# Table of the next block's matmuls: five instead of seven in the eighth step, eight in three later steps, seven in the last

### Which function is being tuned?

```python
u = einsum('btd,bdr->btr', x, a2)
mid = gelu(einsum('btd,dl->btl', x, base_down) + einsum('btr,blr->btl', u, b2))
v = einsum('blr,btl->btr', b1, mid)
x1 = x + (x + einsum('btl,kl->btk', mid, base_up) + einsum('bkr,btr->btk', a1, v))
xW = einsum('ntd,dg->ntg', x1, Wx) + b
def step(carry, xw_t):
    prev_h, prev_c = carry
    a = xw_t + prev_h @ Wh                     # 512 -> 2048
    i, f, o, g = sigmoid, sigmoid, sigmoid, tanh of the four quarters of a
    next_c = f * prev_c + i * g
    next_h = o * tanh(next_c)
    return (next_h, next_c), next_h
out = x1 + hs                                  # hs: next_h of all 512 tokens
```

### What does the change do?

The table of units per step is another one; nothing else is edited. Counted from one, the eighth step takes 5 units instead of 7, the tenth, eleventh and twelfth take 8 instead of 7, and the sixteenth takes 7 instead of 8. The ninth and the thirteenth to fifteenth keep 7. Each of the pieces wx0 to wx7 is finished in the same step as before (ninth to sixteenth). The transposes of the tokens ahead stay in the eighth step.

```diff
 UNITS = (("u", 4), ("mid", 20), ("v", 4), ("x1", 20)) + tuple((f"wx{i}", 8) for i in range(2 * GATES))
-SLOT_SIZES = (6, 6, 6, 6, 8, 8, 8, 7, 7, 7, 7, 7, 7, 7, 7, 8)
+SLOT_SIZES = (6, 6, 6, 6, 8, 8, 8, 5, 7, 8, 8, 8, 7, 7, 7, 7)
 MATMULS = [(unit, i) for unit, size in UNITS for i in range(size)]
 SLOT = [MATMULS[sum(SLOT_SIZES[:k]):sum(SLOT_SIZES[:k + 1])] for k in range(BT)]
```

### What does the profiler show before the change?

How to read it: one execution, slowest core, us unless ns; L and a number is a source line. 1 busy time by engine, 2 the same in 40 slices (tenths; PEclk the granted TensorE clock), 3 DMA queues, 4 the chain that set the end, 5 groups by cost and what they waited for, 6 DMA issues and landing times.

```text
span 2535.7 us, 168631 instructions
## 1 busy us (share of the span) xinstructions
PE 2354.6 (93%) x78753; PEld 2086.4 (82%) x78753; DVE 1879.4 (74%) x8102; ACT 563.3 (22%) x2178; POOL 36.7 (1%) x20
## 2 busy tenths in 40 slices
PE   4699999999999999999999999999999999999997
PEld 2388888888888888888888888888888888888886
DVE  2167777777777777777777777777777777777776
ACT  3112222222222222222222222222222222222221
POOL 3100000000000000000000000000000000000000
PEclk8899999999999999999999999999999999999999
DMA  9800000000000000000000000000000000000000
GB/s 378 347 9 13 13 6 11 13 13 13 13 12 5 13 13 13 13 13 10 8 13 13 13 13 13 8 10 13 13 13 13 12 6 12 13 13 13 9 8 7
DMA packets 30629, 72.88 MB, mean 29 GB/s; under 512 B 10756, under 2 KB 10976, under 8 KB 28904
## 3 DMA queue, kind: packets, MB, share of 16 engines
q1 hardware_dynamic: 25176, 51.18, 6.1%
q10 hardware_dynamic: 4496, 10.65, 1.1%
q0 software_dynamic: 256, 0.26, 0.0%
HBM read 53.67 MB, written 8.39 MB: 24 GB/s over the span
## 4 chain that ended last, share of the span: by engine, by line
PE 71%; DVE 23%; DMA 3%; issue 2%; SPq 0%; ACT 0%; DVEq 0%
PE ps_rec L518 57%; DVE xw L691 7%; PE ps_turn L442 5%; DVE w_sb L696 5%; PE ps_prep L442 5%; DMA w_sb<-in_L_cond_W_dram 3%; DVE w_sb L703 3%; DVE h_sb L718 3%; DVE gates L708 2%; DVE h_sb L713 2%; PE ps_y L442 2%; DVE h_sb L722 1%; PE ps_ada L442 1%; PE ps_ada L499 1%; PE ps_ada L492 1%
## 5 line engine op out<-in xcount | busy, mean ns | idle before, releaser
L518 PE MATMUL ps_rec<-wh_parts,h_sb 128*32 128x256 bf16 x49152 | 1461.3, 273 | 114.2 <-DVE h_sb L722 109.4
L518 PEld LDWEIGHTS ps_rec<-wh_parts,h_sb 128*32 128x32 bf16 x49152 | 1225.2, 97 | 336.1 <-DVE h_sb L722 278.7
L691 DVE STREAM_TRANSPOSE xw<-ps_rec 128x256 f32<-128x256 f32 x1024 | 469.0, 458 | 306.4 <-PE ps_rec L518 273.1
L358 ACT ACTIVATE gates<-w_sb 128x64 f32<-128x64 f32 x1024 | 263.3, 257 | 1348.5 <-DVE w_sb L696 1289.7
L442 PE MATMUL ps_prep<-pool_region,wx_sb 128*32 128x128 f32 x16384 | 497.1, 273 | 0.6 <-DVE pool_region L677 0.3
L442 PEld LDWEIGHTS ps_prep<-pool_region,wx_sb 128*32 128x32 f32 x16384 | 450.7, 110 | 2.2 <-DVE xw L685 0.9
L696 DVE TENSOR_REDUCE w_sb<-xw 128x64 f32<-128x256 f32 x1024 | 426.9, 417 | 17.6
L361 ACT ACTIVATE w_sb<-gates 128x16 f32<-128x16 f32 x1024 | 221.4, 216 | 515.9 <-DVE gates L708 515.9
L713 DVE SCALAR_TENSOR_TENSOR h_sb<-gates,w_sb 128x16 f32<-128x16 f32 x1024 | 197.9, 193 | 144.4 <-ACT w_sb L361 144.4
L718 DVE TENSOR_TENSOR h_sb<-h_sb 128x16 f32<-128x16 f32 x1024 | 197.1, 193 | 34.9
L722 DVE TENSOR_TENSOR h_sb<-h_sb 128x16 f32<-128x16 f32 x1024 | 190.6, 186 | 17.4
(11 more groups left out here) (90 smaller groups left out, 599.5 us busy)
## 6 DMA issues: line engine op xcount, KB each, us to landing
w_sb<-in_L_cond_W_dram SPq DMA_DIRECT2D x16, 2048.0 KB, 21.6
out_dram<-w_sb SPq DMA_DIRECT2D x256, 32.0 KB, 2.3
x_sb<-in_x_dram SPq DMA_DIRECT2D x248, 32.0 KB, 2.5
xw<-in_L_cond_Wh_dram ACTq DMA_DIRECT2D x4, 1024.0 KB, 11.2
wx_sb<-in_L_cond_Wx_dram ACTq DMA_DIRECT2D x4, 1024.0 KB, 12.2
pool_region<-in_L_cond_W_dram SPq DMA_DIRECT2D x1, 1024.0 KB, 6.8
wx_sb<-in_L_cond_base_up_dram ACTq DMA_DIRECT2D x1, 1024.0 KB, 19.6
down_sb<-in_L_cond_base_down_dram ACTq DMA_DIRECT2D x1, 1024.0 KB, 14.5
```

The costliest lines, as they stand in the source:

```text
L358: nc.scalar.activation(gates[nh][:, 0:GATES * HG], inputs[nh], ACT.Tanh, scale=0.5).then_inc(gates_done[nh], 1)
L518: last = nc_mm(ps_rec[nh][GROUP * j:GROUP * j + GROUP, 0:GATES * HU], h_bits[:, c, :, 1], rhs[:, :, u0:u0 + HU], start=(first and w == 0), ...
L691: nc.vector.transpose(xw[par][:, nh, :, :, s:s + LEAD], ps_rec[nh][:, 0:GATES * HU]).then_inc(turn_done[nh], 1)
```

### How fast was the old version?

| | before |
|---|---|
| time, median of 3 runs (lowest to highest) | 2539.84 us (2538.05 to 2545.3) |
| the profiled execution's own time; its span | 2537.48 us; 2535.7 us |
| granted TensorE clock, mean | 0.99 |
| TensorE matmul busy | 2354.6 us (93%) |
| VectorE busy | 1879.4 us (74%) |
| ScalarE busy | 563.3 us (22%) |
| chain that ended last, by engine | PE 71%, DVE 23%, DMA 3%, issue 2% |
| one recurrence matmul, line 518, x49152 | 273 ns mean |
| one addition of the bias to a piece, line 685, x256 | 604 ns mean |

### Did it help?

New time over old: 0.9979, so close to no change.

| | before | after |
|---|---|---|
| time, median of 21 runs (lowest to highest) | 2539.48 us (2536.04 to 2545.43) | 2533.93 us (2529.28 to 2540.35) |
| ratio after / before, 95% interval | | 0.9979 (0.9971 to 0.9987) |
| span of the profiled execution | 2535.7 us | 2529.6 us |
| start of the first, start of the last recurrence step | 142.77, 2521.97 us | 140.70, 2515.89 us |
| eighth and ninth step together, median of 30 blocks | 9.49 us | 9.29 us |

The change makes the kernel 0.21% faster, 5.3 us by the ratio (3.3 to 7.4). The last three rows go by the starts of the steps' recurrence matmuls, as the chain of waits has them. A block is 16 steps.

The account below looks back on a forecast made before the run. The recurrence's loop (TensorE's matmuls, then VectorE) bounds ordinary steps at 4.63 to 4.64 us; only the eighth overruns. Saving 30 x (0.22 - 0.015), about 6.2 us, from 2539.8 gives 2533.6 us, range 2530.8 to 2537.2.

Parts of the forecast that it names:

- The loop sets an ordinary step, at 4.63 to 4.64 us.: Ordinary step: TensorE's recurrence matmuls, about 2.89 us, then VectorE's work until h's first half is complete; 4.63 to 4.64 us.
- An overrun of 0.34 us costs only 0.22, since the next step gives part of it back.: Eighth step needs 4.98 us of TensorE, 0.34 over the loop; eighth and ninth take 9.50 us against 9.28.
- The forecast sum: Gain over 30 blocks with transposes: 30 x (0.22 - 0.015), about 6.2 us off 2539.8, giving 2533.6 us, 0.24% less.
- Five units bring the step under the loop.: Eighth step with five units needs 2.86 + 1.09 + 0.59 = 4.54 us of TensorE, under 4.64, so 0.22 us goes.
- Three more steps of eight units cost 0.015 us a block together.: Tenth to twelfth steps become like the seventh, stay at 4.64 to 4.65 us and give back 0.005 us each.
- The strongest way to be slower: Eight units not quite fitting in three successive steps, 0.1 us over each: 9 us lost against 6.6 gained, ending at 2542 us.
- The sixteenth step's lighter load brings nothing.: Sixteenth step, eight units to seven: it already fitted under the loop, so the lighter load gains nothing.

Follow-up runs that it names:

- second trace of the changed kernel: The changed kernel run once more, unedited, beside the kernel before on one chip: 2531.73 us against 2538.04, ratio 0.9974 (0.9965 to 0.9983).
- four further traces: Traces of six units, eights alone, transposes a step later and the change again; first recurrence step at 142.50 us for the last, 146.02, 142.38 and 142.10 for the others.

### Why was the prediction right?

**The main cause.** The eighth step of each block held seven units of the next block's matmuls and the transposes of the tokens ahead, 4.97 us of TensorE by the chain of waits, while the loop of the recurrence lets an ordinary step take 4.64; the change takes two units out of it. Eighth and ninth step together fell from 9.49 to 9.29 us in the median of 30 blocks, and a second trace of the changed kernel has 9.29 again: 30 x 0.2 = 6 us, with 5.3 us measured by the ratio 0.9979 (0.9971 to 0.9987). With one unit taken out of that step and none of the steps from the ninth to the fourteenth touched, the kernel took 2531.91 us beside 2531.73 for the whole change and 2538.04 for the kernel before. With seven units left in it and only the later steps re-dealt, it took 2539.36 us. With the transposes moved into the ninth step, the overrun went there with them (4.97 us, and 4.64 for the eighth) and the kernel took 2536.61 us, a ratio of 0.9994 (0.9985 to 1.0003).

**The loop sets an ordinary step, at 4.63 to 4.64 us.** Held. With the change the eighth step joined the ordinary ones, at 4.64 us, and VectorE's last part of the first half of h ends the wait ahead of the ninth. The prediction calls what follows the recurrence VectorE's work on the second half; by the chain's rows it is both: the second half's transpose, gate inputs and products (lines 691, 696 and 703), with the cell and h of the first half between them.

**An overrun of 0.34 us costs only 0.22, since the next step gives part of it back.** The price held, the split of it only in part. With six units in the eighth step the chain has 4.75 us for it and 4.53 for the next, and the two cost 9.28 us, nothing over two ordinary ones. But the prediction added up rows whose last, the transposes, ends by a model: the next recurrence's first matmul starts 0.07 us before that end (at 1372.45 against 1372.52 us in a block with six units). By the matmuls' starts the overrun before the change was 0.26 to 0.27 us, of which the next step gave back 0.05. That is TensorE's pause for the second half of h in mid-recurrence, which a late step does not have (its 96 matmuls take 2.81 instead of 2.86 us). The forecast sum took the price over both steps, where 0.34 x 30 would have been 10 us, beyond the interval of the measured ratio. The price, 9.50 - 9.28 = 0.22 us, came from one block; the median of all is 0.21.

**Five units bring the step under the loop.** True, but more than was needed: the prediction set the goal at the loop's 4.64 us, where a sum of rows of 4.76 us is already free (0.07 us of it is the modelled end, 0.05 the pause). Six units gave the same time as five, 2531.91 and 2531.73 us.

**Three more steps of eight units cost 0.015 us a block together.** The size is not far off: the tenth to twelfth step together took 13.929 us on average before, 13.937 in the second trace of the changed kernel and 13.950 in the first, which has a stall in them (below). The strongest way to be slower, 0.1 us over in each of the three, did not come: alone these steps took 4.64 to 4.65 us and the kernel 1.0004 of the time before.

**The sixteenth step's lighter load brings nothing.** Held: 4.64 us before and after.

**What the sum did not hold.** The forecast 6.2 us is 0.24%, the first measurement 0.21% and the second 0.26% (0.9974, 0.9965 to 0.9983). The spans of the first traces, one before and one after, differ by 6.1 us, and that this agrees with the forecast is chance: 2.07 us of it lay ahead of the first step, where the starts of four further traces scatter by 3.9 us, and the steps themselves gained 4.0. The 2 us missing in that trace are isolated stalls of TensorE, of which the prediction said nothing (below); the second trace has hardly any, and gained 6.2 us in the steps. Whether stalls also set the first measurement's 5.3 us below 6.2 is not shown, and its interval (3.3 to 7.4 us) holds both.

### What carries over to other kernels?

When filler work is dealt to the steps of a loop, compare each step's sum on the filling engine with the loop's period, and treat the one step over it; the others have nothing to give. Price an overrun over two steps and not one: a wait inside the next step, for an input that is now early, takes back what it can, so a small overrun is free and only the rest is paid. Read the overrun from starts and not from a sum of rows with modelled ends: here 0.12 us by the rows were 0.04 to 0.05 by the starts. An experiment that halves the relief (here one unit instead of two) tells that threshold from a proportional price in one run, and may show a smaller edit that is as good.

### What did the runs show of the hardware?

TensorE stalls now and then, in these traces mostly for a quarter to half a microsecond, with nothing in the trace that it waits for. The weight loads of the changed kernel's first trace, in the twelfth and thirteenth step of one block, from the timeline:

```profile
1083.70 1.36 PEld L518 LDWEIGHTS ps_rec<-wh_parts,h_sb 128*32 128x32 bf16 x49 [0.31 <-DVE h_sb L722]
1085.32 1.21 PEld L518 LDWEIGHTS ps_rec<-wh_parts,h_sb 128*32 128x32 bf16 x47 [0.26 <-issue]
...
1088.59 0.44 PEld L518 LDWEIGHTS ps_rec<-wh_parts,h_sb 128*32 128x32 bf16 x17 [0.30 <-DVE h_sb L722]
1089.34 0.67 PEld L518 LDWEIGHTS ps_rec<-wh_parts,h_sb 128*32 128x32 bf16 x28 [0.32 <-issue]
```

0.26 and 0.32 us are lost in the middle of a recurrence, at a granted clock of 1.00, and this block is 0.50 us longer than 16 steps of 4.643. Three of the 31 blocks of this trace are 0.50 to 0.68 us too long. The kernel before had one such block, 0.3 us beyond its usual excess; there the stall, of 0.32 us, fell into the recurrence of the eighth step. What the stalls are was not tried and stays open, and so does whether more steps of eight units expose the kernel to more of them. The two traces of the same changed kernel differ by 2.2 us in it (2.6 against 0.45 us of excess), so one pair of traces can't tell. The kernel with the three steps of eight units alone, which has as many such steps as the changed one, exceeds by 6.8 us where the kernel before does by 6.6 (most of both is the eighth step's price), which speaks against a large effect, by one trace of each.
